# Transposed softmax probabilities in pairs of PSUM banks, read by ScalarE with one 1024-column instruction

## What was changed

The four lower PSUM banks are allocated as one tensor, and the two banks of a tile are addressed as one block of 1024 columns. ScalarE takes the high part and the low part with one instruction each in place of two. The semaphores count tiles and no longer halves: the transposes signal once after all eight, the two subtractions once after both. A version of `low_probs` for VectorE is written, but its list of tiles (`LO_VECTOR`) is empty, so that it emits nothing.

```diff
-    pT_bank = [[shared.lower[2 * k + j][:, :].rearrange("p (t m) -> p t m", t=PER_BANK) for j in range(2)] for k in range(2)]
+    pT_bank = [shared.lower_banks[:, 2 * k:2 * k + 2, :].rearrange("p j (t m) -> p (j t) m", t=PER_BANK) for k in range(2)]
...
+    LO_VECTOR = ()
+    LO_SCALAR = tuple(t for t in range(NT) if t not in LO_VECTOR)
...
         def turn_probs(b, u, it):
             pe.wait_ge(probs_ready, NT * b + it + 1)
             if started(b, it):
-                pe.wait_ge(pT_lo_ready, 2 * NT * b + 2 * it - 2)
-            for j in range(2):
-                for t in range(PER_BANK):
-                    cols = slice((j * PER_BANK + t) * P, (j * PER_BANK + t + 1) * P)
-                    last = nc.tensor.matmul(pT_bank[it % 2][j][:, t, :], probs[it % 2][:, cols], ident[:, :],
-                                            start=(t == 0), stop=False, is_transpose=True, skip_group_check=True)
-                last.then_inc(pT_ready, 1)
+                pe.wait_ge(*low_part(b, it - 2))
+            for t in range(NT):
+                last = nc.tensor.matmul(pT_bank[it % 2][:, t, :], probs[it % 2][:, t * P:(t + 1) * P], ident[:, :],
+                                        start=(t % PER_BANK == 0), stop=False, is_transpose=True, skip_group_check=True)
+            last.then_inc(pT_ready, 1)
...
         def subtract_high(b, u, it):
-            for j in range(2):
-                pe.wait_ge(pT_hi_ready, 2 * NT * b + 2 * it + j + 1)
-                nc.tensor.matmul(pT_bank[it % 2][j][:, :, :], minus_ident[:, :], pT_hi[it % 2][:, j * PER_BANK:(j + 1) * PER_BANK, :],
-                                 start=False, stop=True, skip_group_check=True).then_inc(pT_rest, 1)
+            if it in LO_VECTOR:
+                return
+            pe.wait_ge(pT_hi_ready, NT * b + it + 1)
+            for j in range(2):
+                blocks = slice(j * PER_BANK, (j + 1) * PER_BANK)
+                last = nc.tensor.matmul(pT_bank[it % 2][:, blocks, :], minus_ident[:, :], pT_hi[it % 2][:, blocks, :],
+                                        start=False, stop=True, skip_group_check=True)
+            last.then_inc(pT_rest, 1)
...
         def high_probs(b, u, it):
             if started(b, it):
                 act.wait_ge(mix_ready, NT * b + it - 1)
-            for j in range(2):
-                act.wait_ge(pT_ready, 2 * NT * b + 2 * it + j + 1)
-                nc.scalar.activation(pT_hi[it % 2][:, j * PER_BANK:(j + 1) * PER_BANK, :], pT_bank[it % 2][j][:, :, :],
-                                     ACT.Copy).then_inc(pT_hi_ready, 1)
+            act.wait_ge(pT_ready, NT * b + it + 1)
+            nc.scalar.activation(pT_hi[it % 2][:, :, :], pT_bank[it % 2], ACT.Copy).then_inc(pT_hi_ready, 1)
 
         def low_probs(b, u, it):
-            for j in range(2):
-                act.wait_ge(pT_rest, 2 * NT * b + 2 * it + j + 1)
-                nc.scalar.activation(pT_lo[it % 2][:, j * PER_BANK:(j + 1) * PER_BANK, :], pT_bank[it % 2][j][:, :, :],
-                                     ACT.Copy).then_inc(pT_lo_ready, 1)
+            if it in LO_VECTOR:
+                return
+            act.wait_ge(pT_rest, subtracted(b, it))
+            nc.scalar.activation(pT_lo[it % 2][:, :, :], pT_bank[it % 2], ACT.Copy).then_inc(pT_lo_scalar, 1)
...
-        shared.lower = [ctx.enter_context(nc.psum_tensor(f"lower{k}", [P, HALF], F32)) for k in range(4)]
+        shared.lower_banks = ctx.enter_context(nc.psum_tensor("lower", [P, 4, HALF], F32))
+        shared.lower = [shared.lower_banks[:, k, :] for k in range(4)]
```

More of the change, by code:

```diff
@@ L138, in attention_part @@
     logits_ready, leaky, neg_max_ready = sem("logits_ready"), sem("leaky"), sem("neg_max_ready")
-    probs_ready, pT_ready, pT_hi_ready, pT_lo_ready = (
-        sem("probs_ready"), sem("pT_ready"), sem("pT_hi_ready"), sem("pT_lo_ready"))
+    probs_ready, pT_ready, pT_hi_ready = sem("probs_ready"), sem("pT_ready"), sem("pT_hi_ready")
+    pT_lo_scalar, pT_lo_vector = sem("pT_lo_scalar"), sem("pT_lo_vector")
     pT_rest, minus_ready = sem("pT_rest"), sem("minus_ready")
@@ L186, in started, with subtracted, low_part @@
         return it >= 2 or not (isinstance(b, int) and b == 0)
+    LO_VECTOR = ()
+    LO_SCALAR = tuple(t for t in range(NT) if t not in LO_VECTOR)
+    def subtracted(b, it):
+        return len(LO_SCALAR) * b + LO_SCALAR.index(it) + 1
+    def low_part(b, it):
+        if it < 0:
+            b, it = b - 1, it + NT
+        if it in LO_VECTOR:
+            return pT_lo_vector, len(LO_VECTOR) * b + LO_VECTOR.index(it) + 1
+        return pT_lo_scalar, subtracted(b, it)
     def lo_count(r):
@@ L290, in turn_probs, with subtract_high @@
             if started(b, it):
-                pe.wait_ge(pT_lo_ready, 2 * NT * b + 2 * it - 2)
-            for j in range(2):
-                for t in range(PER_BANK):
-                    cols = slice((j * PER_BANK + t) * P, (j * PER_BANK + t + 1) * P)
-                    last = nc.tensor.matmul(pT_bank[it % 2][j][:, t, :], probs[it % 2][:, cols], ident[:, :],
-                                            start=(t == 0), stop=False, is_transpose=True, skip_group_check=True)
-                last.then_inc(pT_ready, 1)
-        def subtract_high(b, u, it):
-            for j in range(2):
-                pe.wait_ge(pT_hi_ready, 2 * NT * b + 2 * it + j + 1)
-                nc.tensor.matmul(pT_bank[it % 2][j][:, :, :], minus_ident[:, :], pT_hi[it % 2][:, j * PER_BANK:(j + 1) * PER_BANK, :],
-                                 start=False, stop=True, skip_group_check=True).then_inc(pT_rest, 1)
+                pe.wait_ge(*low_part(b, it - 2))
[3 more added lines that the diff above has]
+            last.then_inc(pT_ready, 1)
+        def subtract_high(b, u, it):
+            if it in LO_VECTOR:
+                return
+            pe.wait_ge(pT_hi_ready, NT * b + it + 1)
+            for j in range(2):
+                blocks = slice(j * PER_BANK, (j + 1) * PER_BANK)
+                last = nc.tensor.matmul(pT_bank[it % 2][:, blocks, :], minus_ident[:, :], pT_hi[it % 2][:, blocks, :],
+                                        start=False, stop=True, skip_group_check=True)
+            last.then_inc(pT_rest, 1)
         AHEAD_AT = 6
@@ L313, in mix @@
                 pe.wait_ge(prep_lo, LOS * b + LOS)
-            pe.wait_ge(pT_lo_ready, 2 * NT * b + 2 * it + 2)
+            pe.wait_ge(*low_part(b, it))
             if started(b, it):
@@ L416, in exponentials @@
             if started(b, it):
-                act.wait_ge(pT_ready, 2 * NT * b + 2 * it - 2)
+                act.wait_ge(pT_ready, NT * b + it - 1)
             nc.scalar.activation(probs[it % 2][:, :], logits[it % 2][:, :], ACT.Exp, bias=neg_max[:, u, it:it + 1],
@@ L521, in prep, with low_probs @@
                 nc.vector.tensor_tensor(h_lo[u][:, t, :], src[:, 0:FEAT], f32(h_hi[u][:, t, :]), ALU.subtract).then_inc(prep_lo, 1)
+        def low_probs(b, u, it):
+            if it not in LO_VECTOR:
+                return
+            dve.wait_ge(pT_hi_ready, NT * b + it + 1)
+            nc.vector.tensor_tensor(pT_lo[it % 2][:, :, :], pT_bank[it % 2], f32(pT_hi[it % 2][:, :, :]),
+                                    ALU.subtract).then_inc(pT_lo_vector, 1)
         def leaky_relu(b, u, it):
@@ L682, in steps @@
                     normalise_mix(b - 1, 1 - u, NT - 1)
+                ahead(b, u, it, 1, following, low_probs)
                 ahead(b, u, it, 4, following, mask)
@@ L724, in vector @@
             mask(0, 0, it)
+            if it == 3:
+                low_probs(0, 0, 0)
         steps(0, 0, range(6), True, first=True)
```

## The program it belongs to

```python
h = jnp.einsum('bnc,cf->bnf', x, W)
e = jax.nn.leaky_relu(s1[:, :, None] + s2[:, None, :], negative_slope=0.2)
e = e * mask[None, :, :]
att = jax.nn.softmax(e, axis=2)
h_prime = jnp.einsum('bij,bjf->bif', att, h)
x = layernorm(x + jax.nn.elu(h_prime + beta * h))
# second layer: gated graph network, 3 steps on the same adjacency
for _ in range(3):
    a_in = jnp.einsum('nm,bmd->bnd', adj, h)
    ...
x = layernorm(x + h)
```

## Baseline

| what | value |
| --- | --- |
| median of 3 runs | 1569.68 us (1569.45 to 1570.68) |
| span of the profiled execution | 1567.8 us |
| TensorE, busy share of the span | 1490.8 us (95%) |
| VectorE | 969.5 us (62%) |
| ScalarE | 768.7 us (49%) |

### Profiler output for the unedited kernel

One profiled execution on the slowest core, in us unless ns is written; L12 is line 12 of the kernel. 1 busy time (PEld: TensorE's weight loads), 2 busy tenths in 40 slices (PEclk: granted clock), 3 DMA queues, 4 the chain that ended last, 5 costly groups with the idle time before them and its releaser, 6 DMA issues.

```text
span 1567.8 us, 21549 instructions
## 1 busy us (share of the span) xinstructions
PE 1490.8 (95%) x7925; PEld 1259.1 (80%) x7925; DVE 969.5 (62%) x1842; ACT 768.7 (49%) x1303; POOL 126.6 (8%) x67
## 2 busy tenths in 40 slices
PE   5998999998889999999999999999999999999996
PEld 4988989888878888888788888878888888888884
DVE  5899999999935454365653345574344567334447
ACT  4988889888634343333443333443333344333322
POOL 1223313233000000000000000000000000000001
PEclk8999999999999999999999999999999999999998
DMA  5011122122220000002200000220000021000002
GB/s 201 28 41 55 67 80 80 44 69 75 82 108 1 1 1 0 1 7 75 83 1 0 1 0 1 81 82 1 0 0 1 1 81 54 1 0 1 0 3 78
DMA packets 34150, 58.34 MB, mean 37 GB/s; under 512 B 2704, under 2 KB 28048, under 8 KB 32016
## 3 DMA queue, kind: packets, MB, share of 16 engines
q1 hardware_dynamic: 34064, 57.16, 10.5%
HBM read 40.38 MB, written 16.78 MB: 36 GB/s over the span
## 4 chain that ended last, share of the span: by engine, by line
PE 78%; DVE 14%; issue 6%; ACT 2%; DMA 0%; DVEq 0%; SPq 0%; ACTq 0%
PE upper L943 26%; PE lower L914 23%; PE lower L943 16%; DVE logits L532 4%; PE upper L323 4%; PE lower L937 3%; PE upper L284 2%; DVE logits L526 2%; DVE x L593 1%; PE lower L296 1%; PE upper L927 1%; PE upper L925 1%; ACT logits L411 1%; DVE elu_neg L553 1%; PE lower L304 1%
## 5 line engine op out<-in xcount | busy, mean ns | idle before, releaser
L914 PE MATMUL lower<-adjT_hi,state_hi 128*128 128x512 f32 x768 | 306.5, 399 | 12.3 <-ACT cand L1118 6.4
L914 PE MATMUL lower<-adjT_hi,state_lo 128*128 128x512 f32 x768 | 305.0, 397 | 0.0
L914 PEld LDWEIGHTS lower<-adjT_hi,state_hi 128*128 128x128 f32 x768 | 145.6, 190 | 49.0 <-ACT cand L1118 7.3
L1188 DVE SCALAR_TENSOR_TENSOR reset<-reset,adj_rows 128x512 f32<-128x512 f32 x96 | 66.4, 692 | 185.2 <-ACT reset L1099 185.2
L914 PEld LDWEIGHTS lower<-adjT_hi,state_lo 128*128 128x128 f32 x768 | 145.5, 189 | 35.0
L1162 DVE TENSOR_TENSOR aT_lo<-lower,aT_hi 128x512 fp32r<-128x512 f32 x96 | 64.9, 689 | 168.5 <-ACT aT_hi L1061 166.1
L1061 ACT ACTIVATE aT_hi<-lower 128x512 fp32r<-128x512 f32 x96 | 55.7, 595 | 201.6 <-PE lower L914 201.6
L943 PE MATMUL upper<-aT_hi,gate_lo 128*128 128x512 f32 x384 | 151.8, 395 | 0.0
L943 PE MATMUL upper<-aT_lo,gate_hi 128*128 128x512 f32 x384 | 151.7, 395 | 0.0
L943 PE MATMUL upper<-aT_hi,gate_hi 128*128 128x512 f32 x384 | 151.7, 395 | 0.0
L1089 ACT ACTIVATE adj_rows<-upper,bias 128x512 f32<-128x512 f32 x96 | 64.4, 691 | 115.7 <-PE upper L943 115.5
(11 more groups left out here) (137 smaller groups left out, 3573.0 us busy)
## 6 DMA issues: line engine op xcount, KB each, us to landing
x_res<-in_x_dram SPq DMA_DIRECT2D x8, 1024.0 KB, 5.4
x_rows<-x SPq DMA_DIRECT2D x16, 512.0 KB, 2.7
state_rows<-x_rows SPq DMA_DIRECT2D x8, 1024.0 KB, 6.6
adj_rows<-x_rows SPq DMA_DIRECT2D x8, 1024.0 KB, 4.8
x_in<-in_x_dram SPq DMA_DIRECT2D x7, 1024.0 KB, 6.8
out_dram<-adj_rows SPq DMA_DIRECT2D x7, 1024.0 KB, 4.5
adj_rows<-in_adj_dram SPq DMA_DIRECT2D x8, 512.0 KB, 10.1
x_in<-in_x_dram SPq DMA_DIRECT2D x2, 512.0 KB, 6.9
```

Source lines behind the costliest of these rows:

```text
L914: last = nc.tensor.matmul(lower[q][:, :], w, m, start=(i == 0), stop=(i == len(prods) - 1))
L1188: nc.vector.scalar_tensor_tensor(out=reset[:, o, :], in0=reset[:, o, :], scalar=1.0, in1=hT[s][:, o, half(c)], op0=ALU.add, op1=ALU.mult). ...
```

## Forecast, written ahead of the run

The prediction took VectorE to bound most of the attention stage, busy 326.81 of 340 us. It summed 1569.7 - 1.5 (gain) + 4 (lateness) to about 1572 us and forecast 1571.5 us, between 1564 and 1578.

## On the chip

Slower: a run takes 0.52% more time than it did.

| | before | after |
| --- | --- | --- |
| median | 1569.57 us (1569.33 to 1570.68, 4 runs) | 1577.90 us (1577.55 to 1579.58, 4 runs) |
| span of the profiled execution | 1567.8 us | 1576.0 us |
| ratio | | 1.0052, 95% interval 1.0038 to 1.0066 |

A forecast was written before the change was run, and what follows sets the result against it.

The forecast's parts named there:

- The gated stage keeps its instructions and does not move: Gated stage, behind the attention stage: its instructions are unchanged, so its time was to stay the same, with no term in the sum.
- What bounds the attention stage, and what the change saves there: Attention stage: VectorE bounds most of it; merging 128 instruction pairs saves ScalarE 0.03 to 0.06 us each, 4 to 8 us.
- The price of the later start: Attention stage: high part about 0.45 us later, low part about 0.25; at most about 16 us on ScalarE, 4 reaching VectorE.
- The forecast of where the gain would fall: Attention stage: VectorE gains only through shorter waits for `logits`, 8.5 us in all; gain put at 1 to 2 us.
- The feared larger loss: Attention stage: TensorE might have to stall for the high part before each subtraction, taking the kernel to 1578 us.

## Looking back

### Why the range held and the sum did not

The kernel took 1577.9 us where 1571.5 us were forecast, just inside 1564 to 1578. That it lay inside is luck: 1578 was the price of TensorE stalling for the high part before each subtraction, which did not happen, and the main cause was in no term. The sum gave 2.5 us of loss (1572.2 us, forecast as 1571.5), and 8.3 us came. Slower had a chance of 0.30, less than within 0.2%. Two causes are shown: where TensorE's code of the gated loop lies, and ScalarE's later start on the high part.

**"The gated stage keeps its instructions and does not move": this step failed, and it is the main cause.** From the attention stage's last `rstd` to the last `out_rstd` (two small instructions of GpSimd that mark the layer norms of the two stages) the gated stage took 1129.0 us in place of 1123.9 us, 5.1 of the 8.2 us between the two profiles. The change took 31 wait instructions out of TensorE's program ahead of the gated loop. The loop's first instruction is 9666 and no longer 9697. After the loop's two turns TensorE now stopped for 1.58 and 1.32 us, five products in, with nothing awaited, and then ran ten and eleven products at the lower clock level (0.63 us each against 0.39). The queue of instructions moved 60 transfers of 16.4 KB where it had moved 58. With 31 instructions put back into a branch that is never taken, the changed kernel lost both stops and its ratio to before fell from 1.0052 to 1.0023. With 225 instructions in that branch (the same remainder by 256 as the changed kernel's), the unchanged kernel got a stop of 1.60 us at the same product at the first turn, was late at the loop's head and stopped for 0.29 us at the second, and took 1.0017 (1.0007 to 1.0026) times as long. So by runs the place of the code is worth 4.6 us when taken away and 2.7 us when put in (0.29% and 0.17%), against 5 us in the profiles.

What the stop is, is inferred from the place, the period and the transfers. Coming back to the loop's head, TensorE needs the block of code that holds it; the loop has 2614 instructions, and its code is transferred anew each time round. In both kernels TensorE waits 3.2 to 3.3 us for ScalarE's `cand` (the last activation of the iteration before) just then, and the load of that block can hide behind it. In the changed kernel the stop falls 14 instructions behind the head, at instruction 9680: the block that holds the head ends there, and the next transfer is waited for in the open. In the unchanged kernel the head, 9697, lies behind that boundary, and most of a block comes with it. No trace shows which block a transfer carried. Page "Runtime: NRT & Kernel Launch" of the Trainium skill, section "Instruction fetch mechanics", says that the program is refilled in blocks of 16 KiB, ahead only in sequence, and that a taken branch to a target outside what is held must fetch it first; the transfers of 16.4 KB and the stop behind the branch agree. The same section says that crossing a block's boundary is mostly hidden; behind this loop's turn it was not.

**What bounds the attention stage, and what the change saves there: right.** VectorE is the engine that feels it, and the wide instruction takes 1.03 us against 1.09 us for the pair, 0.06 us each time, the upper end of what was forecast (0.03 to 0.06).

**The price of the later start: right mechanism, and about the right size.** It was forecast that the high part starts 0.45 us later where ScalarE waits for TensorE, that this makes at most 16 us of lateness (32 tiles, a count that was one of waits for single banks), and that 4 us of it reach VectorE, less 1.5 us of gain, so 2.5 us net. From 60 to 400 us ScalarE's waits for the transposes and subtractions grew from 31.1 to 44.7 us, by 13.6 us, the high part's from 32 to 41 waits, and VectorE's for the scores (`logits`) from 8.5 to 10.5 us. From the first to the last `rstd` of the two profiles it is 1.9 us: VectorE's wait for the logits at the changeover from one batch to the next grew from 0.44 to 0.69 us, so that one half of a batch takes 24.01 and not 23.77 us, six times, 1.5 us of the 1.9. By runs it is 3.4 to 3.6 us (ratio 1.0023, 1.0014 to 1.0033, with the code moved back). The hand-over by tiles, put alone into the unchanged kernel with two narrow instructions, measured the same 1.0022 and the same 24.01 us. The low part made wide by itself measured 1.0007 (0.9998 to 1.0017) and left 23.76 us. So the cost is in the main the high part's wait for all eight transposes, and nothing of the gain by the wide instruction can be seen in the time.

**The forecast of where the gain would fall failed in part.** VectorE's waits for logits were to get shorter by 1 to 2 us of 8.5; they grew to 10.5 us. ScalarE's saved 0.06 us comes behind a wait for TensorE that grew from 19.3 to 36.6 us in total, and so buys nothing.

**The feared larger loss** (TensorE stalling for the high part before each subtraction, 1578 us) did not come: TensorE's weight loads waited for it 0.3 us in all.

Open: 1.9 us in the profiles against 3.4 us in the runs for the attention stage. Single executions of one kernel differ by 4.6 us (1571.08 to 1575.66), and stretches around a changeover differed by up to 1.6 us between profiles of kernels that do the same work there (26.79 and 25.23 us); what makes up the rest stays open. Open too is why the stop put into the unchanged kernel cost 2.7 us by runs and its removal from the changed one gave 4.6 us; their intervals allow one value for both.

### What to carry to other kernels

A hand-over made coarser to merge two instructions is to be priced at the consumer's later start, not at the saved overhead: here 0.58 us of standing still where it mattered, against 0.06 us saved. Two halves that overlap already have next to nothing to merge. And any edit that changes the number of instructions of an engine ahead of a loop moves that loop: compare the iterations of untouched stages first, and where they differ, put the same number of instructions into a branch that is not taken before believing anything about the edit.

### What the runs showed of the hardware

A stop of TensorE of 1.3 to 1.6 us in the middle of a chain of products, labelled "issue", came with one more transfer on the instruction queue, and the products around it took 11.6 us in place of 9.1: of the 2.5 us what is not the stop is the clock. Right behind a wait of 3.2 to 3.3 us TensorE was in both turns of the changed kernel still at 0.39 us a product for the first few; the further stop was followed by eight to eleven at 0.63 us, the lower of the levels 1.2 and 2.4 GHz. Even with no further stop the number of slow products behind the same wait was not the same from one turn to the next: after 3.2 to 3.4 us of waiting it was 5 or 7 in the kernel before and 12 in one turn of the kernel with the wide low part, whose iteration took 233.9 us instead of 232.6.

One ScalarE instruction that reads 1024 columns across two neighbouring PSUM banks took 1.03 us, no more than the 1.06 us of an exponential over 1024 columns of an ordinary tile; crossing the bank costs nothing that shows.

On entering the gated stage, past a branch, TensorE stood for 5.3 to 5.8 us on "issue" in all six profiles.
